# Two encoder layers on one core: later halves for VectorE's moments and searches in the top attention, and first loads issued one stage earlier

## What was changed

A class `Heads` holds query, key and value tiles and their semaphores, allocated ahead of both the projection and the attention. `project` issues the loads of the first two steps while its last two batch entries are still computed; `gather_project` issues queries and keys of the first step behind its last stores, and its VectorE writes the mask rows at its start. `attend` no longer waits for the rows of ones ahead of its first matmul, only ahead of `turn_neg`; GpSimd writes all four tiles of ones. In the cost model of `attend_top`, `moments` is not placed before 2 us have passed since the residual, and `search` is put into a later half, at least 3 us after the bias is added, without holding up the parts of the next tile.

```diff
+class Heads:
+    def __init__(self, c, stack, tag, width, ahead):
+        self.ahead = ahead
+        self.qs = [c.sbuf(stack, f"{tag}_qs{i}", [P, HG, S], BF16) for i in range(G)]
...
 def project(...)                       # SyncE, behind the stores of quarter k of batch entry b
+                    if (b, k) in ((2, 0), (2, 3)):
+                        g = k // 3
+                        sp.wait_ge(stored[0], 16 + step_stores)
+                        load_queries(sp, c, 0, g, heads.qs[g], heads.loaded[g])
+                    elif (b, k) in ((2, 1), (3, 0)):
+                        g = b - 2
+                        sp.wait_ge(stored[2], 16 + step_stores)
+                        load_keys(sp, c, 0, g, heads.ks[g], heads.loaded[g])
+                    elif (b, k) in ((2, 2), (3, 1)):
+                        g = b - 2
+                        sp.wait_ge(v_out, 16 * 2)
+                        load_values(sp, c, 0, g, heads.vs[g], heads.v_loaded[g])
...
 def attend(...)
-                load_step(sp, c, b, g, qs[g], ks[g], loaded[g])
-                sp.dma_start(vs[g][:, :, :].rearrange("p n w -> p (n w)"), c.vd[b, :, g, :]).then_inc(v_loaded[g], 16)
+                if s >= heads.ahead:
+                    load_step(sp, c, b, g, qs[g], ks[g], loaded[g])
+                    load_values(sp, c, b, g, vs[g], v_loaded[g])
...
-            for i in range(2, G):
+            for i in range(G):
                 pool.memset(ks[i][PARTS * HD:P, :, :], 1.0).then_inc(ready, 1)
...
-            pe.wait_ge(ready, G + 1)
             if causal:
...
             score_units(0, 0, range(units))
             score_units(0, 1, range(EARLY - 1))
+            pe.wait_ge(ready, G)
             turn_neg(0, 0)
...
-            dve.memset(neg[:, :, :], 0.0).then_inc(ready, 1)
-            for i in range(2):
-                dve.memset(ks[i][PARTS * HD:P, :, :], 1.0).then_inc(ready, 1)
-            dve.wait_ge(ready, G + 1)
+            dve.memset(neg[:, :, :], 0.0).then_inc(neg_clear, 1)
...
             maxima(0, 0, range(units))
+            dve.wait_ge(neg_clear, 1)
             negate(0, 0)
...
 def attend_top(...)                    # the cost model
+                    if name == "moments" and free + 2.0 > begins[half] and half < 2 * rounds:
+                        break
+                    if name == "search" and half < 2 * rounds:
+                        later = half + 1
+                        while begins[later] < free + 3.0 or (name, later) in step_of:
+                            later += 1
+                        step_of[name, later] = T
+                        run[:] = T + 1, 0, max(free, begins[half])
+                        continue
...
-        LAST_ROUND = half // 2 + 1
+        LAST_ROUND = max(h for _, h in step_of) // 2 + 1
...
-                        load_step(sp, c, b, g, qs[g], ks[g], loaded[g])
+                        if b or g >= heads.ahead:
+                            load_step(sp, c, b, g, qs[g], ks[g], loaded[g])
...
-            pe.wait_ge(masks_ok, G * (1 + HG))
...
 def gather_project(...)                # SyncE
+            sp.wait_ge(stored, 16 * 2 * QUARTERS)
+            for g in range(heads.ahead):
+                load_step(sp, c, 0, g, heads.qs[g], heads.ks[g], heads.loaded[g])
             sp.wait_ge(v_out, 16 * (G + 1))
-            sp.wait_ge(stored, 16 * 2 * QUARTERS)
...
             dve.memset(eps[:, :], EPS).then_inc(eps_ok, 1)
+            for q, k in zip(heads.qs, heads.ks):
+                dve.tensor_copy(q[PARTS * HD:P, :, :]...)      # the mask rows, moved from attend_top
```

More of the change, by code:

```diff
@@ L169, in _, with load_parts, load_queries, load_keys @@
                 pool.wait_ge(filled, 19)
-def load_step(sp, c, b, g, q, k, loaded):
[L175 to L186, removed]
+class Heads:
+    def __init__(self, c, stack, tag, width, ahead):
+        self.ahead = ahead
+        self.qs = [c.sbuf(stack, f"{tag}_qs{i}", [P, HG, S], BF16) for i in range(G)]
+        self.ks = [c.sbuf(stack, f"{tag}_ks{i}", [P, HG, width], BF16) for i in range(G)]
+        self.vs = [c.sbuf(stack, f"{tag}_vs{i}", [P, NQ + (1 if ahead == 1 else 0), P], F32) for i in range(G)]
+        self.loaded = [c.sem(c.stack, f"{tag}_loaded{i}") for i in range(G)]
+        self.v_loaded = [c.sem(c.stack, f"{tag}_v_loaded{i}") for i in range(G)]
+def load_parts(sp, dst, parts, runs, loaded):
+    at = 0
+    for part, n, times in runs:
+        rows = slice(at * HD, (at + n * times) * HD)
+        src = parts[part:part + n].rearrange("i d h t -> (i d) h t")
+        if times > 1:
+            src = parts[part:part + 1].broadcast_to([times, HD, HG, dst.shape[2]])
+        sp.dma_start(dst[rows, :, :], src).then_inc(loaded, 16)
+        at += n * times
+def load_queries(sp, c, b, g, q, loaded):
+    load_parts(sp, q, c.qd[b, g], Q_RUNS, loaded)
+def load_keys(sp, c, b, g, k, loaded):
+    load_parts(sp, k, c.kd[k.shape[2]][b, g], K_RUNS, loaded)
+def load_step(sp, c, b, g, q, k, loaded):
+    load_queries(sp, c, b, g, q, loaded)
+    load_keys(sp, c, b, g, k, loaded)
+def load_values(sp, c, b, g, v, loaded):
+    sp.dma_start(v[:, :, :].rearrange("p n w -> p (n w)"), c.vd[b, :, g, :]).then_inc(loaded, 16)
+def project(c, tag, w, qkb, vb, cls, heads, rope=None):
     nc = c.nc
@@ L392, in _, with attend @@
                                        ALU.subtract).then_inc(lo_ok, 1)
-def attend(c, tag, causal, clear=False, fetch=()):
+def attend(c, tag, causal, heads, clear=False, fetch=()):
     nc = c.nc
@@ L410, in attend @@
     with c.stage() as st:
-        qs = [c.sbuf(st, f"{tag}_qs{i}", [P, HG, S], BF16) for i in range(G)]
-        ks = [c.sbuf(st, f"{tag}_ks{i}", [P, HG, S + k0], BF16) for i in range(G)]
-        vs = [c.sbuf(st, f"{tag}_vs{i}", [P, NQ, P], F32) for i in range(G)]
+        qs, ks, vs = heads.qs, heads.ks, heads.vs
         et = c.sbuf(st, f"{tag}_et", [P, 2, HG, S], F32)
@@ L433, in attend @@
         ctx_t = ps_pv[:, :].rearrange("p (n h s) -> p n h s", h=HG, s=STRIP)
-        loaded = [c.sem(st, f"{tag}_loaded{i}") for i in range(G)]
-        v_loaded = [c.sem(st, f"{tag}_v_loaded{i}") for i in range(G)]
+        loaded, v_loaded = heads.loaded, heads.v_loaded
         ready = c.sem(st, f"{tag}_ready")
+        neg_clear = c.sem(st, f"{tag}_neg_clear")
         vcls_mm = c.sem(st, f"{tag}_vcls_mm")
@@ L773, in load_by_position, with attend_top @@
     sp.dma_start(v[0:1, NQ:, :], c.vp[b, g:g + 1, S:S + 1, :]).then_inc(loaded, 16)
-def attend_top(c, tag, w_in, w_out, gate, idx, weight, out):
+def attend_top(c, tag, heads, w_in, w_out, gate, idx, weight, out):
     nc = c.nc
@@ L802, in attend_top @@
     with c.stage() as st:
-        qs = [c.sbuf(st, f"{tag}_qs{i}", [P, HG, S], BF16) for i in range(G)]
-        ks = [c.sbuf(st, f"{tag}_ks{i}", [P, HG, WIDE], BF16) for i in range(G)]
-        vs = [c.sbuf(st, f"{tag}_vs{i}", [P, NQ + 1, P], F32) for i in range(G)]
+        qs, ks, vs = heads.qs, heads.ks, heads.vs
         raw8 = c.sbuf(st, f"{tag}_raw8", [P, 4, 8], F32)
@@ L855, in attend_top @@
         ps_x = c.psum(st, f"{tag}_ps_x", [P, S])
-        loaded = [c.sem(st, f"{tag}_loaded{i}") for i in range(G)]
-        v_loaded = [c.sem(st, f"{tag}_v_loaded{i}") for i in range(G)]
-        masks_ok = c.sem(st, f"{tag}_masks_ok")
+        loaded, v_loaded = heads.loaded, heads.v_loaded
         s_mm = c.sem(st, f"{tag}_s_mm")
@@ L1628, in follow @@
                     normalise(dve, LAST)
[L1630 to L1639, removed]
             dve.tensor_copy(c.ctx[0:B, NT, :], c.vcls[:, :]).then_inc(cls_ok, 1)
@@ L2661, in _, with gather_project @@
                 pool.memset(c.h[:, NT, :], 0.0).then_inc(cleared, 1)
-def gather_project(c, tag, came, w, qkb, vb, weight, fetch, ahead):
+def gather_project(c, tag, came, w, qkb, vb, weight, fetch, ahead, heads):
     nc = c.nc
@@ L2717, in gather_project @@
         v_out = c.sem(st, f"{tag}_v_out")
+        masks_ok = c.sem(st, f"{tag}_masks_ok")
         fetched = 16 * (c.fetches + len(fetch))
@@ L2925, in _ @@
             dve.memset(eps[:, :], EPS).then_inc(eps_ok, 1)
+            for q, k in zip(heads.qs, heads.ks):
+                dve.tensor_copy(q[PARTS * HD:P, :, :].rearrange("p h (a t) -> p (h a) t", t=STRIP),
+                                c.ident_bf[PARTS * HD:P, PARTS * HD:P].rearrange("p (a t) -> p a t", a=1).broadcast_to(
+                                    [STRIP, HG * S // STRIP, STRIP])).then_inc(masks_ok, 1)
+                for h in range(HG):
+                    dve.tensor_copy(k[PARTS * HD:P, h, 1:].rearrange("p (a t) -> p a t", t=STRIP),
+                                    c.mask_qk[PARTS * HD:P, PARTS * HD:P].rearrange("p (a t) -> p a t", a=1
+                                                                                    ).broadcast_to([STRIP, S // STRIP, STRIP])
+                                    ).then_inc(masks_ok, 1)
             wide = va[:, :, :, :, :].rearrange("p g n h s -> p (g n h) s")
@@ L3006, in program @@
```

(17 more changed lines are left out.)

## The program it belongs to

```python
h = _L0_tok_ref(x, ...)                      # softmax(q k / 4) v, 16 heads
h = concatenate([cls_tok, h])                # 513 positions
h = h + _L0_attn_ref(_layernorm(h), ...)     # rotary, causal
h = h + _L0_ffn_ref(_layernorm(h), ...)      # 8 experts, top 2
h = h + _L1_attn_ref(_layernorm(h), ...)     # the top attention
h = h + _L1_ffn_ref(_layernorm(h), ...)      # gate, then 8 experts, top 2

# inside _L1_attn_ref
scores = jnp.where(causal, neg_inf, jnp.einsum('bhqd,bhkd->bhqk', q, k) / math.sqrt(D_HEAD))
vals, idx = jax.lax.top_k(scores, K_S)       # K_S = 32
masked = jnp.put_along_axis(full_like(scores, -inf), idx, vals, axis=-1)
attn = jax.nn.softmax(masked, axis=-1)
out = jnp.einsum('bhqk,bhkd->bhqd', attn, v)
```

## The kernel as it stood

| | before |
|---|---|
| time, median of 3 runs | 2076.37 us (2073.16 to 2081.22) |
| profiled execution, its own time | 2070.6 us |
| profiled execution, span | 2068.9 us |
| TensorE busy | 1463.6 us (71%) |
| VectorE busy | 1434.8 us (69%) |
| ScalarE busy | 840.3 us (41%) |
| GpSimd busy | 579.0 us (28%) |
| granted TensorE clock, mean | 0.801 |
| match_replace and max of the search loop (L1586, L1581) | 322.6 and 301.1 us |

### Profiler output for the unedited kernel

One profiled execution on the slowest core, in us unless ns is written; L12 is line 12 of the kernel. 1 busy time (PEld: TensorE's weight loads), 2 busy tenths in 40 slices (PEclk: granted clock), 3 DMA queues, 4 the chain that ended last, 5 costly groups with the idle time before them and its releaser, 6 DMA issues. The chain is left out here.

```text
span 2068.9 us, 35074 instructions
## 1 busy us (share of the span) xinstructions
PE 1463.6 (71%) x10419; PEld 861.5 (42%) x10420; DVE 1434.8 (69%) x4683; ACT 840.3 (41%) x2077; POOL 579.0 (28%) x1039
## 2 busy tenths in 40 slices
PE   6498988967888650999952477766666677766664
PEld 3122224434444440566631244544444444544543
DVE  3587885656777550111138799989989999899871
ACT  2165665214555410222212444444444545454432
POOL 4100000320000006000024344544555545555440
PEclk9699999987999965999976557767776767676676
DMA  4672230253322412111134100200013001300000
GB/s 158 179 259 81 73 89 9 73 163 90 75 77 53 189 64 83 40 46 46 46 123 129 58 27 27 67 18 9 19 27 82 2 26 35 94 12 1 1 1 12
DMA packets 87487, 137.64 MB, mean 67 GB/s; under 512 B 9720, under 2 KB 68000, under 8 KB 85540
## 3 DMA queue, kind: packets, MB, share of 16 engines
q1 hardware_dynamic: 84068, 127.38, 20.9%
q0 software_dynamic: 3264, 8.41, 1.3%
HBM read 82.50 MB, written 53.76 MB: 66 GB/s over the span
## 5 line engine op out<-in xcount | busy, mean ns | idle before, releaser
L1586 DVE MATCH_REPLACE8 top_left<-top_next,top_left 128x65 f32<-128x65 f32 (+15 forms) x768 | 322.6, 428 | 0.0
L1581 DVE MAX8 top_next<-top_left 128x8 f32<-128x65 f32 (+15 forms) x768 | 301.1, 433 | 0.0
L1494 POOL TENSOR_TENSOR top_e<-top_e,top_left 128x129 f32<-128x129 f32 (+15 forms) x256 | 191.0, 767 | 207.4 <-DVE top_left L1586 207.4
L1311 ACT ACTIVATE top_e<-top_ps_s,top_neg_max 128x129 f32<-128x129 f32 (+15 forms) x256 | 125.0, 488 | 245.7 <-POOL top_neg_max L1479 238.8
L667 DVE TENSOR_REDUCE tok_rowmax<-tok_ps_s 128x1 f32<-128x512 f32 x256 | 166.9, 688 | 42.6 <-PE tok_ps_s L509 40.0
L2152 DVE TENSOR_TENSOR moe_hid<-moe_act_gate,moe_ps_h 128x512 f32<-128x512 f32 x39 | 26.8, 688 | 220.1 <-ACT moe_act_gate L2113 220.1
L1154 PE MATMUL top_ps_pt<-ident,top_e 128*128 128x128 f32 x640 | 144.1, 356 | 36.3 <-issue 33.5
L667 DVE TENSOR_REDUCE rot_rowmax<-rot_ps_s 128x1 f32<-128x128 f32 (+3 forms) x256 | 115.7, 487 | 46.6 <-PE rot_ps_s L512 42.7
L640 ACT ACTIVATE tok_et<-tok_ps_st 128x1024 f32<-128x1024 f32 x128 | 124.2, 1021 | 51.2 <-PE tok_ps_st L543 51.2
L2052 PE MATMUL moe_ps_h<-moe_w,moe_rows_t 128*128 x312 | 142.5, 600 | 0.2 <-issue 0.2
L1154 PEld LDWEIGHTS top_ps_pt<-ident,top_e 128*128 128x128 f32 x640 | 104.8, 185 | 66.4 <-issue 60.0
(11 more groups left out here) (342 smaller groups left out, 3134.7 us busy)
## 6 DMA issues: line engine op xcount, KB each, us to landing
moe_w<-in_moe_w SPq DMA_DIRECT2D x3, 4096.0 KB, 24.5
moe_xs<-zeros SPq DMA_DIRECT2D x1, 5120.0 KB, 20.6
last_xs<-zeros SPq DMA_DIRECT2D x1, 5120.0 KB, 33.5
moe_rows<-moe_xs SPq DMA_DIRECT2D x40, 128.0 KB
moe_ys<-moe_y SPq DMA_DIRECT2D x38, 128.0 KB, 1.7
v_rows<-tok_va SPq DMA_DIRECT2D x4, 1024.0 KB, 5.1
tok_vs<-v_rows SPq DMA_DIRECT2D x16, 256.0 KB
v_rows<-rot_va SPq DMA_DIRECT2D x4, 1024.0 KB, 5.0
```

What stands on the lines that cost most here:

```text
L1311: act.activation(e[:, U % KEPT, 0:keys(U)], row(U), ACT.Exp, bias=neg_max[:, U % 4:U % 4 + 1]).then_inc(e_ok, 1)
L1494: pool.tensor_tensor(e[:, U % KEPT, 0:w], e[:, U % KEPT, 0:w], left[:, U % 4, 0:w], ALU.subtract).then_inc(prob_ok, 1)
L1581: dve.max(next8[:, U % 2, step // 2, :], left[:, U % 4, 0:keys(U)]).then_inc(pick, 1)
L1586: ins = dve.match_replace(left[:, U % 4, 0:w], next8[:, U % 2, step // 2 - 1, :], left[:, U % 4, 0:w], 0.0)
```

## Measured

Change in run time: -2.4%.

The kernel with the change takes 2026.86 us, median of 4 runs (2021.98 to 2029.28), against 2075.11 us for the kernel before, also of 4 runs: 48 us less, a ratio of 0.976 with a 95% interval of 0.9732 to 0.9787. The span of its profiled execution is 2027.6 us against 2068.9, 41.3 us less.

A forecast was written before the change was run, and what follows sets the result against it. The prediction took VectorE to bound the kernel in the top attention. Its terms, 22 + 6 + 8 + 4 = 40 us off 2076, gave about 2037 us, between 2018 and 2060 us.

The forecast's parts named there:

- A third of the removed waits: Top attention: of VectorE's 33.2 us of waits on GpSimd, two thirds gained, the rest returning as waits for scores.
- the way to a slower kernel: Loads delay stores equally, waits return on scores, top attention's tail grows about 10 us: 2086 us; slower given 0.03.
- 22 were forecast: Top attention: 22 us gained from moving VectorE's two waits on GpSimd, ahead of moments and gate searches.
- 6 us were to come from the first attention: First attention's start: 13.4 us from load issue to first score, shortened by 6 us through earlier loads.
- The 7 us: First projection stage: two steps of 2.1 MB moved in take 7 us at 289 GB/s and hold up its last stores.
- 8 us were to come from the rotary attention: Rotary attention's start: loads still awaited after VectorE clears key rows, queue ahead has slack; 8 us gained.
- 4 us were to come from the top attention's start: Top attention's first score: mask copies cost nothing, steps 1 to 3 come only 3 to 4 us sooner; 4 us gained.

## Looking back

### Why the prediction was right in sign and size, and where its terms missed

The forecast was 2037 us, 40 us less; 2026.86 us were measured, 48 us less. The main cause is that VectorE, which bounds the top attention, no longer stands still in the middle of its searches for results of GpSimd. Its waits of 22.2 us ahead of the moments (of the normalisation) and 11.7 us ahead of the searches of the gate are zero after the change, and the stretch of its searches, counted from where all four groups of heads have been loaded, shrank by 37.9 us. With the later halves alone, and every load where it was, the kernel took 2044.25 us against 2074.51, 30.3 of the 48 us; with the moments alone later 2055.22 us, with the searches alone later 2057.1 us. That the sum came this close is partly luck: in the two profiles, which differ by 41.3 us, the searches with their tail and the top attention's start brought 5.7 and 3.6 us more than forecast, and the first and the rotary attention 6 and 1.9 us less. The further 7 us between the profiles and the medians are not traced to any stage. In the Trainium skill, "PSUM — Partial Sum Buffer" says under "Engine vs sequencer instructions" that the queues of ScalarE, VectorE and GpSimd are strict FIFO, first in, first out. The traces agree: with either placement alone, the wait that was moved is gone and the stretch is shorter by about it.

**A third of the removed waits was to come back as waits for scores: this step failed.** None came back there; in the same stretch the waits for scores went from 16.5 to 14.6 us. What was lost was lost in the tail, which the sum put at nothing. The tail behind the last match_replace grew by 10.2 us, which the prediction had only as the way to a slower kernel: the parts of each tile follow one another, so later moments put normalisation, gate and logits of the last tiles later as well. Before, TensorE had the gate's second matrix product of two tiles left in the tail, behind 2012.14 us; after the change it has three, behind 1960.65 us:

```profile
2024.33 6.20 PE L1258 MATMUL top_ps_x<-gate_wo,gate_hid 128*128 128x256 f32 x16 [6.06 <-POOL gate_hid L1070]
2053.51 5.27 PE L1258 MATMUL top_ps_x<-gate_wo,gate_hid 128*128 128x256 f32 x16 [5.85 <-DVE gate_hid L1070]
```

```profile
1960.90 6.00 PE L1301 MATMUL top_ps_x<-gate_wo,gate_hid 128*128 128x256 f32 x16 [0.96 <-POOL gate_hid L1112]
1985.39 5.72 PE L1301 MATMUL top_ps_x<-gate_wo,gate_hid 128*128 128x256 f32 x16 [5.85 <-POOL gate_hid L1112]
2010.57 6.77 PE L1301 MATMUL top_ps_x<-gate_wo,gate_hid 128*128 128x256 f32 x16 [6.02 <-DVE gate_hid L1112]
```

With the searches alone later two of these products were left and the tail did not grow (56.5 us, against 56.8); with the moments alone later three were left and it grew by 6.8 us. How the other 3.4 us come about was not isolated. The net of the searches and the tail is 27.7 us in the two profiles where 22 were forecast.

**6 us were to come from the first attention: this step failed.** It assumed that the loads moved into the first projection stage cost that stage some 7 us, so that 6 of the 13.4 us from its first load to its first score remain. The stage came to its end 13.2 us later, and the first score did not move (86.70 and 86.75 us). The 7 us were the bare DMA time of the 2.1 MB at 289 GB/s; ahead of the last stores they also held up the stores of tiles that ScalarE had to fill again (a wait of 8.59 us), which put off the last store by 9.5 us, and its landing and the barrier took 3.7 us longer. With this attention's early loads taken back, the kernel took 2029.23 us, and its runs overlap those of the whole change. "DMA: Bandwidth & Descriptors" in the Trainium skill says under "Queues, rings and completion order" that on each DMA engine descriptors of a ring are consumed in ring order. The trace agrees as far as it goes: the key stores issued among the loads at 57.61 us let ScalarE go on only at 67.66 us, where before the change half of such stores landed within 3.0 us.

**8 us were to come from the rotary attention: right, and somewhat too high.** Its first score, that of the class token, came 6.1 us sooner, from 468.58 to 462.48 us. Before the change TensorE still waited for keys there:

```profile
468.58 0.56 PE L522 MATMUL rot_ps_cls<-rot_ks,rot_qs 96*128 96x1 bf16 x16 [5.31 <-DMA rot_ks<-k_parts]
```

The stage begins 2.7 us later than before, at 457.4 us, and TensorE spreads the class values at once instead of behind VectorE's fills. The start is now bound by that spread and its copy (3.75 and 1.23 us), no longer by the keys. In the projection ahead of it the queue did have room. Before the change the DMA engines were 52% busy there (last column but one), against 88% from 60 to 68 us in the first projection:

```profile
402.00:436.00 34.00, 34.00 (x96) 17.94 (x95) 24.56 (x44) 9.71 (x16) 8.61 (x9) 1.00 0.52 149
```

No run changed this start alone; its share, like that of the next, is read from the two profiles.

**4 us were to come from the top attention's start: too low.** It was 7.6 us. The mask copies cost almost nothing in the gather stage, as forecast: VectorE's wait for gathered rows there went from 9.8 to 3.9 us, and the last key stores of that stage were issued 5.3 us sooner, where the stage had begun 6 us sooner.

```profile
DVE h L2868 <- DMA moe_got<-moe_ys,row: 9.8, 2, 9.1
```

```profile
DVE h L2903 <- DMA moe_got<-moe_ys,row: 3.9, 2, 3.0
```

But the three later steps came sooner than by the issue time of the first alone: with one step less in the queue, a value load that took SyncE 2.78 us to issue took 0.39 us (first before, then after), and the last group's loads began 13.6 us sooner (1146.61 and 1133.05 us), 7.6 us of it beyond the 6 us by which the stage ahead began sooner.

```profile
1135.58 2.78 SPq L773 DMA_DIRECT2D top_vs<-v_by_position  x1
```

```profile
1126.51 0.39 SPq L810 DMA_DIRECT2D top_vs<-v_by_position  x1
```

### What to carry to other kernels

When an engine that bounds a stage runs an ordered list with other engines' results in it, place those consumers one slot after the producer's likely end. Here the 33.9 us of waits removed were gained in full, as the engine had its own searches to do, but 10.2 us went to the tail: count what is pushed behind the last of that work. Loads moved ahead of a barrier were worth something here where the queue had room, and nothing where the stage ahead ended on its own stores with the DMA engines near full: there the wait moved to the other side of the barrier. Two changes that relieve the same engine can overlap; measure each alone and both together before adding their gains.

### What the runs showed of the hardware that had not been expected

SyncE's own time to issue a DMA grew when many were under way. With the first attention's loads back in their own stage, three key loads took it 1.84 us at 79.29 us and three of the same shapes 6.30 us at 83.17 us, with the first steps' loads still in flight: the first step's keys landed at 87.9 us. The kernel before shows the same, 1.84 us at 78.49 us and 6.07 us at 82.31 us. So such a list of loads delayed what was issued behind it by more than the sum of its undisturbed issue times. Whether the number of loads in flight or their bytes set the delay was not separated.
